# SiLU as x(1 + tanh(x/2)): tanh on ScalarE, the product on VectorE from the PSUM banks, in a Mamba block with a selective scan

### What is the reference?

```python
xz = x @ W_in
xp, z = xz[..., :d_inner], xz[..., d_inner:]
xp = silu(xp)
x_dbl = xp @ W_x
dt = softplus(x_dbl[..., :R] @ W_dt + b_dt)
Bm, Cm = x_dbl[..., R:R + N], x_dbl[..., R + N:]
# per token: h = exp(dt * A) * h + dt * xp * Bm;  y = sum over N of h * Cm
ys = _selective_scan(dt, Bm, Cm, xp, A)
y = (ys + D_skip * xp) * silu(z)
h = layernorm(x + y @ W_out) * gamma + beta
```

### What was edited?

ScalarE takes the hyperbolic tangent of half the argument from the bank in place of the copy, in the table set of the exponential, and the SiLU block at j = 14 with its two table loads goes. VectorE reads that and the bank once more and writes x(1 + tanh(x/2)), which is twice SiLU(x), and this operation, not ScalarE's, drains the bank. The factors of two are taken up in `w_rows` (0.5) and `w_out` (0.25), once. The VectorE operations stand before scan 5 (Z0), behind scan 5 (Z1), before scan 7 (Z2), before scan 13 (M0), behind scan 13 (M1) and behind scan 14 (M2). The semaphores `silu_done` and `gate_done` become `x_tanh` and `z_tanh`.

```diff
@@ -617,8 +617,10 @@
             nc.scalar.activation(A[:], A[:], ACT.Exp).then_inc(act_prep, 1)
 
             act.wait_ge(pool_prep, POOL_CONST)
-            nc.scalar.activation(w_rows[:, :, DT0:DT0 + R], wx_raw[:, :, 0:R], ACT.Copy).then_inc(act_prep, 1)
-            nc.scalar.activation(w_rows[:, :, 0:2 * NS], wx_raw[:, :, R:R + 2 * NS], ACT.Copy).then_inc(act_prep, 1)
+
+            nc.scalar.activation(w_rows[:, :, DT0:DT0 + R], wx_raw[:, :, 0:R], ACT.Copy, scale=0.5).then_inc(act_prep, 1)
+            nc.scalar.activation(w_rows[:, :, 0:2 * NS], wx_raw[:, :, R:R + 2 * NS], ACT.Copy, scale=0.5)\
+                .then_inc(act_prep, 1)
             act.wait_ge(act_prep, ACT_CONST)
             act.wait_ge(dve_prep, ALL_DVE)
             nc.scalar.preload_act_table_set("exp_and_others")
@@ -645,11 +647,12 @@
             def step(s):
                 f, a, c = s.batch.plus(2), s.batch.plus(1), s.batch.plus(-1)
 
-                def gates(of, item, first, names):
+                def gates(of, item, first, names, done):
+
                     for m in names:
                         bank = wait_filled(act, s, f"{item}{m}")
-                        nc.scalar.activation(xz[:, of.par, first + m, :], bank[:, 0:NTOK], ACT.Copy)\
-                            .then_inc(drains(s, f"{item}{m}"), 1)
+                        nc.scalar.activation(xz[:, of.par, first + m, :], bank[:, 0:NTOK], ACT.Tanh, scale=0.5)\
+                            .then_inc(done, 1)
 
                 def hidden(names):
                     for m in names:
@@ -692,9 +695,9 @@
                     if j == 4 and s.ahead:
                         if s.behind:
                             act.wait_ge(y_read, c.count(KD, KD))
-                        gates(a, "Z", KD, (0, 1))
+                        gates(a, "Z", KD, (0, 1), z_tanh)
                     if j == 6 and s.ahead:
-                        gates(a, "Z", KD, (2,))
+                        gates(a, "Z", KD, (2,), z_tanh)
                     if j == 8 and s.behind:
                         turned("U", x2T)
                     if j in (9, 10, 11) and s.behind:
@@ -704,9 +707,9 @@
                     if j == 12 and s.front:
                         if s.scan:
                             act.wait_ge(fold_done, s.batch.count(UNITS, 2 * QUADS + 1))
-                        gates(f, "M", 0, (0, 1))
+                        gates(f, "M", 0, (0, 1), x_tanh)
                     if j == 13 and s.front:
-                        gates(f, "M", 0, (2,))
+                        gates(f, "M", 0, (2,), x_tanh)
 
                     decay_of(j + DECAYS)
 
@@ -737,16 +740,6 @@
                         wait_drained(act, s, "F5")
                         nc.scalar.activation(gT[:], gT[:], ACT.Gelu_apprx_tanh).then_inc(gelu_done, 1)
                         nc.scalar.preload_act_table_set("exp_and_others")
-                    if j == 14 and (s.front or s.ahead):
-                        nc.scalar.preload_act_table_set("silu_and_others")
-                        for item in ("M1", "M2") if s.front else ("Z1", "Z2"):
-                            wait_drained(act, s, item)
-                        if s.front:
-                            nc.scalar.activation(xz[:, f.par, 0:KD], xz[:, f.par, 0:KD], ACT.Silu).then_inc(silu_done, 1)
-                        if s.ahead:
-                            nc.scalar.activation(xz[:, a.par, KD:2 * KD], xz[:, a.par, KD:2 * KD], ACT.Silu)\
-                                .then_inc(gate_done, 1)
-                        nc.scalar.preload_act_table_set("exp_and_others")
 
             run(act, step)
 
@@ -830,7 +823,9 @@
                     if j > 0 and s.scan:
                         sums(s.batch, j - 1)
                     if j == 0 and s.ahead:
-                        pe.wait_ge(silu_done, a.count(1, 1))
+
+                        for item in (2, 3) if s.out else (1, 2):
+                            wait_drained(pe, s, item)
                         bank, full = begin(s, "X0")
                         for k in range(KD):
                             last = nc.tensor.matmul(bank[0:DT0 + R, 0:NTOK], w_rows[:, k, :], xz[:, a.par, k, :],
@@ -970,6 +965,7 @@
             dve.wait_ge(pe_prep, 2)
             link(nc.vector.tensor_copy(row_table[:], work[1][:, 0:64]))
 
+            link(nc.vector.tensor_scalar(w_out[:], w_out[:], 0.25, None, ALU.mult))
             dve.wait_ge(act_prep, 1)
             link(nc.vector.tensor_scalar(A[:], A[:], -1.0, SLOWEST, ALU.mult, ALU.min))
             assert prep[0] == ALL_DVE
@@ -1007,13 +1003,12 @@
 
             def gate(b, k):
 
-                dve.wait_ge(gate_done, b.count(1, 1))
                 dve.wait_ge(fold_done, b.count(UNITS, (8, 12, 16)[k]))
                 nc.vector.tensor_tensor(yz[:, k, :], y_ps[:, y_bank(b, k), 0:NTOK], xz[:, b.par, KD + k, :], ALU.mult)\
                     .then_inc(y_read, 1)
 
             def step(s):
-                f, c, e = s.batch.plus(2), s.batch.plus(-1), s.batch.plus(-2)
+                f, a, c, e = (s.batch.plus(k) for k in (2, 1, -1, -2))
 
                 def embed():
                     wait(dve, h_posted, s.batch.count(1, 1))
@@ -1022,6 +1017,14 @@
                                             pos[:], ALU.add).then_inc(drains(s, "P0"), 1)
                     wait_drained(dve, s, "P0")
                     moments(f, 0, h[:, f.par], (txt_copied, f.count(1, 1)))
+
+                def silu(of, item, first, m, made):
+
+                    bank = work[s.work(f"{item}{m}")[0]]
+                    dve.wait_ge(made, of.count(KD, m + 1))
+                    x = xz[:, of.par, first + m, :]
+                    nc.vector.scalar_tensor_tensor(x, x, 1.0, bank[:, 0:NTOK], ALU.add, ALU.mult)\
+                        .then_inc(drains(s, f"{item}{m}"), 1)
 
                 def sum_tokens(t0, t1, bank, x, out):
                     return nc.vector.tensor_tensor(out[:, t0:t1, :],
@@ -1059,8 +1062,24 @@
                         gate(s.batch, 0)
                     if j == 13 and s.scan:
                         gate(s.batch, 1)
+                    if j == 5 and s.ahead:
+                        silu(a, "Z", KD, 0, z_tanh)
+                    if j == 7 and s.ahead:
+                        silu(a, "Z", KD, 2, z_tanh)
+                    if j == 13 and s.front:
+                        silu(f, "M", 0, 0, x_tanh)
                     if s.scan:
                         scan(s.batch, j)
+                    if j == 5 and s.ahead:
+                        silu(a, "Z", KD, 1, z_tanh)
+                    if j == 13 and s.front:
+                        silu(f, "M", 0, 1, x_tanh)
+                    if j == 14 and s.front:
+                        silu(f, "M", 0, 2, x_tanh)
+                    if j == 15 and s.ahead:
+
+                        wait_drained(dve, s, "Z1")
+                        wait_drained(dve, s, "Z2")
                     if j == 0 and s.out:
                         output()
                     if j == 2 and s.behind:
@@ -1083,7 +1102,7 @@
 TOPS = 1 + 2 * 4 + 2
 G_READY = TOPS + 3 + 1 + 9
 ROWS_READY = G_READY + 5 + 6
-ALL_DVE = ROWS_READY + 17 + 2
+ALL_DVE = ROWS_READY + 17 + 3
 
 
 # ---- launch: one core; the host only lays data out ----
```

More of the change, by code:

```diff
@@ L219, in build @@
         xn_done = sem("xn_done")
-        silu_done = sem("silu_done")
-        gate_done = sem("gate_done")
+        x_tanh = sem("x_tanh")
+        z_tanh = sem("z_tanh")
         gelu_done = sem("gelu_done")
```

### Where does the old version spend its time?

One profiled execution on the slowest core, in us unless ns is written; L12 is line 12 of the kernel. 1 busy time (PEld: TensorE's weight loads), 2 busy tenths in 40 slices (PEclk: granted clock), 3 DMA queues, 4 the chain that ended last, 5 costly groups with the idle time before them and its releaser, 6 DMA issues.

```text
span 4649.4 us, 63715 instructions
## 1 busy us (share of the span) xinstructions
PE 3573.8 (77%) x16165; PEld 2087.0 (45%) x16165; DVE 3848.3 (83%) x3768; ACT 3361.2 (72%) x6023; POOL 3753.8 (81%) x2786
## 2 busy tenths in 40 slices
PE   3677877877877877877877877877877877877876
PEld 2344544444444444444444444444444444444444
DVE  6788888888888888888888888888888888888885
ACT  1677777777777777777777777777777777777774
POOL 2788888888888888888888888888888888888884
PEclk9688888888888888888888888888888888888877
DMA  2332332332332332332332332332332322322320
GB/s 58 120 111 93 107 110 93 107 110 88 112 110 87 112 110 83 116 110 83 116 106 85 118 106 86 118 105 86 119 101 90 119 96 95 119 98 93 113 86 20
DMA packets 187983, 464.56 MB, mean 100 GB/s; under 512 B 23701, under 2 KB 97236, under 8 KB 187952
## 3 DMA queue, kind: packets, MB, share of 16 engines
q1 hardware_dynamic: 182352, 463.54, 29.8%
q0 software_dynamic: 5600, 0.67, 0.1%
HBM read 388.14 MB, written 82.18 MB: 101 GB/s over the span
## 4 chain that ended last, share of the span: by engine, by line
PE 31%; issue 21%; DVE 17%; POOL 16%; ACT 12%; DMA 1%; DVEq 1%; POOLq 1%; ACTq 0%; SPq 0%
PE work L801 12%; DVE states L994 10%; PE y_ps L788 6%; POOL big L539 6%; PE y_ps L823 4%; ACT states L635 4%; ACT xn L642 4%; DVE big L1004 3%; POOL corr L590 3%; PE work L815 2%; POOL h_post L580 2%; POOL xn L571 2%; PE y_ps L787 2%; ACT L739 2%; PE work L808 2%
## 5 line engine op out<-in xcount | busy, mean ns | idle before, releaser
L994 DVE TENSOR_TENSOR_SCAN states<-states,big 128x972 f32<-128x972 f32 x1024 | 2236.6, 2184 | 597.5 <-ACT states L635 556.9
L539 POOL TENSOR_TENSOR big<-big,bcr 128x972 f32<-128x972 f32 x1024 | 2302.3, 2257 | 441.8 <-DVE states L994 294.7
L635 ACT ACTIVATE states<-big,A 128x324 f32<-128x324 f32 x3072 | 1463.5, 523 | 284.7 <-DVE big L1004 282.8
L1004 DVE TENSOR_TENSOR big<-states,bcr 128x972 f32<-128x972 f32 x1024 | 1192.7, 1165 | 80.4
L788 PE MATMUL y_ps<-big,fold 128*32 128x324 f32 x6144 | 955.2, 492 | 365.0 <-DVE big L1004 365.0
L801 PE MATMUL work<-xT,w_in 96*128 96x324 f32 x1536 | 632.8, 561 | 190.8 <-ACT xz L651 189.7
L788 PEld LDWEIGHTS y_ps<-big,fold 128*32 128x32 f32 x6144 | 185.3, 112 | 860.4 <-DVE big L1004 509.8
L801 PEld LDWEIGHTS work<-xT,w_in 96*128 96x128 f32 x1536 | 347.2, 242 | 494.7 <-ACT xz L651 226.0
L801 PE MATMUL work<-x2T,w 96*128 96x324 f32 x1536 | 491.6, 465 | 0.6 <-ACT x2T L670 0.6
L815 PE MATMUL work<-ident,xn 98*96 98x98 f32 (+1 forms) x768 | 144.7, 330 | 424.1 <-ACT xn L642 403.3
L823 PEld LDWEIGHTS y_ps<-w,gT 128*128 128x128 f32 x1536 | 379.0, 267 | 26.0 <-issue 12.2
(11 more groups left out here) (129 smaller groups left out, 4520.2 us busy)
## 6 DMA issues: line engine op xcount, KB each, us to landing
big<-dt_blocks SPq DMA_DIRECT2D x256, 486.0 KB, 4.9
big<-u_blocks SPq DMA_DIRECT2D x256, 486.0 KB, 4.8
bcr<-bc_rows SPq DMA_DIRECT2D x128, 648.0 KB, 4.8
img<-img_dram SPq DMA_DIRECT2D x64, 588.0 KB, 3.7
u_blocks<-u SPq DMA_DIRECT2D x192, 162.0 KB
dt_blocks<-dt SPq DMA_DIRECT2D x192, 161.5 KB
out_dram<-obuf SPq DMA_DIRECT2D x64, 147.0 KB
out_dram<-obuf SPq DMA_DIRECT2D x64, 96.0 KB
```

Source lines behind the costliest of these rows:

```text
L539: nc.gpsimd.tensor_tensor(rows3(dBx[:, r, :]), rows3(u_rep[:, chunk, :]), bcr[:, b.par, 0, q, None, :].broadcast_to([P, ROWS, NTOK]), ALU. ...
L635: last = nc.scalar.activation(states[:, buf, t], dt_rep[:, chunk, t], ACT.Exp, scale=A[:, e, q:q + 1])
L994: nc.vector.tensor_tensor_scan(states[:, buf, 0:UNIT], states[:, buf, 0:UNIT], dBx[:, j % DRIVES, :], 0.0, ALU.mult, ALU.add).then_inc(sca ...
L1004: nc.vector.tensor_tensor(rows3(prod[:, r, :]), rows3(states[:, buf, 0:UNIT]), bcr[:, b.par, 1, q, None, :].broadcast_to([P, ROWS, NTOK]), ...
```

### How long did it take before?

| what | value |
|---|---|
| median of 3 runs | 4647.06 us |
| profiled execution | 4651.15 us, span 4649.4 us |
| busy: VectorE (DVE) | 3848.3 us, 83% |
| busy: GpSimd (POOL) | 3753.8 us, 81% |
| busy: TensorE (PE) | 3573.8 us, 77% |
| busy: ScalarE (ACT) | 3361.2 us, 72% |
| scan: busy, idle before it for ScalarE's decay (`states` L635) | 2236.6 us, 556.9 us |
| gating multiply `yz` from `y_ps` and `xz`, 128x324 (L1012), median | 484 ns |
| SiLU over the Z half of one step starts at, and over that of the next | 2303.72, 2373.96 us |
| VectorE at j = 7: embedding add starts, and the weighing behind it and its moments | 2334.11, 2335.89 us |

### Faster or slower?

New time over old: 1.0469, so slower.

| what | before | after |
|---|---|---|
| median | 4647.12 us (4645.89 to 4650.95, 4 runs) | 4868.83 us (4866.58 to 4869.3, 4 runs) |
| ratio to before | | 1.0469, 95% interval 1.0456 to 1.0482 |
| span of the profiled execution | 4649.4 us | 4867.6 us |
| VectorE busy | 3848.3 us | 3971.7 us |
| ScalarE busy | 3361.2 us | 3088.2 us |

The kernel is 4.7% slower, 222 us. ScalarE has 273 us less to do, VectorE 123 us more.

What follows compares the result with a forecast made beforehand. The prediction took VectorE to bound at the seam of two batches; 2.9 us (M0, M2) and 1.5 us (Z2) gave 4.4 us a batch, about 60 times 264 us: 4647 + 264 = 4911, taken as 4900 us, range 4770 to 4985.

Steps and rivals of the forecast that it cites:

- The end of the SiLU block: Seam of two batches, where VectorE bounds: about 4.6 us of ScalarE a batch goes, releasing nobody, counted as nothing.
- The strongest way to the other side: ScalarE's freed 4.6 us shorten scans' decay waits, added 2.9 us fall idle: 1.7 us a batch less, 4540 us; faster 0.06.
- M0 before scan 13: VectorE waits for M0's tanh behind GELU, so scan 14 starts 2.5 us later a batch.
- M2 behind scan 14: VectorE's product behind scan 14 adds 0.4 us a batch, making 2.9 us that stay.
- Z2 before scan 7: Scan 7 slips 4.5 us for Z2 behind the logarithm; unit 9's decay and the second normalisation follow, the latter 1.5 us later.
- Z0 and Z1: Around scan 5: they slip it by about 1.5 us and are absorbed, since GpSimd bounds there.
- The sum: Whole kernel: 4.4 us a batch times about 60 steady-state batches, 264 us, gives 4911, taken as 4900 us.

### Why was the prediction right in its mechanism, and where it was off?

**The main cause.** The kernel lost 222 us (4647.1 to 4868.8) because VectorE, which runs its program in order, was made to stand ahead of scans 13 and 7 for a tanh that ScalarE delivers late: that of M0, the first tile of the x half, behind GELU, and that of Z2, the last tile of the gate, behind the logarithm of the softplus. VectorE's products waited 592.9 us for the tanhs in all. With all six products kept at full size, but those of Z0, Z1, Z2, M0 and M1 moved behind the weighing that follows the scan of their place, the kernel took 4681.6 us, although VectorE was busy 3997.2 us, more than the 3971.7 of the changed kernel, and its wait for the tanhs fell to 85.6 us. With the products cut from 324 columns to 8 and every wait kept, it still took 4817.2 us, with VectorE busy only 33 us longer than before. So the added work is not the main cause. Nor is it that VectorE drains the banks in ScalarE's place: TensorE's weight loads waited 259.7 us for the drains with all products moved, and 258.2 after the change.

**The end of the SiLU block was forecast to release nobody, and it released next to nobody.** With the block and its two table loads gone and nothing added, the kernel took 4641.3 us, 7 us less (ratio 0.9985, 0.9976 to 0.9995), for 286 us less of ScalarE. At the seam of two batches VectorE's scans 15 and 0 started 3.4 us apart beside the block, and they do so without it. The strongest way to the other side, a gain of 107 us, needed ScalarE's time to carry into the waits for decays; without the block those were 562.3 us against 556.9.

**M0 before scan 13 was forecast at 2.5 us a step, and M2 behind scan 14 at 0.4 more.** The wait was as read: scan 14 starts 4.44 us after M0's tanh starts, where it started 2.13 us after M0's copy, so 2.3 us. M2 was mis-sized: from scan 14 to scan 15 it is 3.56 us (2481.72 - 2478.16) against 3.39 (from 2366.78 to 2370.17), 0.17 and not 0.4 us, as VectorE has a gap there between a scan and the weighing that waits for its end. By scan 4 of the next batch nothing is left of it, 23.26 us behind scan 14 against 23.28. The step lost another 0.35 us, which the forecast did not have, from there to the first normalisation (2.39 us against 2.05), where TensorE's matmuls run. Moving M0 and M1 alone behind the weighing gave back 119 us.

**Z2 before scan 7 was forecast to hold up ScalarE's second normalisation, the one ahead of the feed-forward, by 1.5 us; on average it is 1.15.** The chain is as forecast: the product of unit 7 comes late, then the decay of unit 9 behind it, which waits 4.17 us, then the normalisation. What was off is that one step stood for all. The kernel before alternates between two kinds of step, of 70.2 and 69.7 us. Z2 comes 14.1 us behind the first normalisation in the one and 12.3 in the other, and the second normalisation 5.87 or 7.60 us behind Z2, so that it comes after 19.9 us in both, where GpSimd's shift, its operand, releases it. After the change it comes 7.32 us behind Z2 in every step. The forecast read the first kind, whose difference is indeed 1.45 us; in the other 12.3 and 7.32 would come out under 19.9, and nothing would be lost. By this estimate the average would be 0.7 us. The other 0.4 is there because Z2 itself now comes later, 13.75 us behind the first normalisation against 13.24, which the forecast did not have and the runs do not explain. So that 1.15 lies so near to 1.5 is in part luck. Moving Z0, Z1 and Z2 as well as M0 and M1 gave back 69 us more.

**Z0 and Z1 were forecast to hold up scan 5 by 1.5 us and to be absorbed.** That was not run by itself; VectorE waited 1.33 us ahead of Z0 in a step after the change, and whether it was absorbed is not shown. With all products moved 34 us were left over the kernel before, for which the forecast had only M2's share; the step is 0.5 us longer there, 0.4 of it between M0 and the first normalisation.

**What the forecast left out** is TensorE's clock. The mean granted clock is 0.835 before and 0.814 after. Before the change, four matmuls of TensorE ahead of the first normalisation took 1.46 us in every other step and 2.53 in the rest, 2.0 on average; after it they took 2.46 on average, as in this step:

```profile
2424.11 1.30 PE L781 MATMUL y_ps<-big,fold 128*32 128x324 f32 x6 [3.00 <-DVE big L1000]
2425.34 2.53 PE L801 MATMUL work<-dt_rows,w_dt 48*128 48x324 f32 x4
```

With operations of the same size that wait for no tanh in place of the products (4746.8 us, mean granted clock 0.808) they took 2.53 us in every step; with the waits kept and the products cut to 8 columns (4817.2 us, 0.824) 2.05 on average, as before the change. The waits alone cost 165 us and the work alone 95, together more than the 222: put on top of the waits, the work cost only 57. The clock is a likely reason, as the work alone lost the short form of these matmuls in every step and the waits alone did not, but no run held the clock fixed, and it stays open.

**The sum** was 4.4 us a step, 264 us, and 3.7 us a step, 222 us, were measured: M and M2 2.6 for 2.9 (2.3 of it M0's wait and 0.35 the stretch with TensorE's matmuls), Z 1.15 for 1.5, and -0.1 in the feed-forward. The wait at M0, over half of the loss, came out within a tenth of its forecast. That the total came so near is in part luck, as M2 and Z2 were priced too high and two stretches were not priced at all.

### What carries over to other kernels?

Where engines run their programs in order, ask of an operation that moves to another engine what its input waits for, and what stands behind it there: one of 0.16 us ahead of a scan cost as much idle time as one of 0.49 (612.9 and 592.9 us in all). Put it behind work that needs nothing of it, and where that engine waits anyway; here this made 4868.8 us into 4681.6 with the same instructions. Time given back by an engine is worth only what it takes off the wait that ends last at that place: 286 us of ScalarE were worth 7 us here. Read more than one period of a loop before you price a place in it, since steps can be of two kinds. And where TensorE's clock changes from step to step, do not add up the costs of single runs: three kernels had the same step of 71.68 us here, the one with M0 and M1 alone moved (4750.3 us) and the two with test operations in place of the products, with operands in SBUF (4757.0) or one of them in PSUM (4746.8).

### What did the runs show of the hardware?

- A VectorE operation with both inputs in SBUF (128x348, f32) took 511 ns in the median but 1033 on average and up to 9152, and ran long almost only where a GpSimd operation on two tensors was under way: 150 of 154 then took over 0.6 us, and one of the 223 others; the same kind with one input in PSUM (128x324) took 479 to 494 ns in all 375 cases, beside the same GpSimd work. GpSimd's multiplies grew from 2257 to 2289 ns on average in the first case and stayed at 2257 in the second. The Trainium skill, SBUF — State Buffer, section "Who interferes with whom", has the rule: a VectorE instruction with two SBUF inputs contends with a GpSimd instruction that reads SBUF, one with at most one, outside its two-port modes, does not. This case's traces agree, with those numbers. A test operation meant to cost what another costs needs its operands in the same memories.
- ScalarE's tanh from a bank took the 0.44 us of the copy it replaced, and needed no table load beside the exponential. The Trainium skill, ScalarE: Activation LUTs, section "Table sets: the hidden batching unit", lists tanh in the set of the exponential; the trace agrees, with no load between a decay and a tanh.
- The same four matmuls (48x324) took 1.46 us where the granted clock of the stretch was 0.76 and 2.52 us where it was 0.57. The idle time just ahead of them does not tell which: behind 2.87 us of it they took 1.49 us in one step (granted clock 0.82) and 2.52 in another (0.55) of the run whose products were cut to 8 columns.
